# First head group in plain FP32 products, rope table waited for alone, new orders of work

## The chip, the cores and the metric

The kernel runs on the 8 cores of one Trainium2 chip, as one program with the same instructions on each; each core has two of the 16 sequences, and no data goes from core to core. The metric is the device time of the slowest core, in microseconds (us), the median over several runs.

## The reference

The input is x, 16 sequences of 256 rows and 256 columns. Four blocks follow, each added to its input:

```python
x = x + attention(layernorm(x))      # 16 query heads in 4 groups, D = 128, causal
x = x + ffn(layernorm(x))            # silu(x Wg) * (x Wu), then Wd, 1024 hidden
x = x + rwkv(layernorm(x))           # time mix, channel mix, with two more layernorms
x = x + ffn(layernorm(x))            # the same weights again

# attention
qkv = einsum('bsh,oh->bso', x, w_qkv)
q, k = layernorm(q, qn_g, qn_b), layernorm(k, kn_g, kn_b)
q = q * cos + rotate_half(q) * sin   # k in the same way
scores = q k^T / sqrt(D), masked where key > query
out = (softmax(scores) v) w_o^T
```

All of it is in FP32, and the inputs are FP32.

## The kernel before

**Split products.** A matrix product is made of three matmuls in the type fp32r (function `products`, line 207): each operand is split in a rounded part "hi" and a rest "lo" = value - hi, and hi*hi, hi*lo and lo*hi are added up in PSUM. So each operand needs two passes of an engine ahead of its product: a copy to hi (ScalarE, `act.copy`) and a subtraction to lo (VectorE or GpSimd). Weights are split in place: raw weights and their lo part share memory (`split_weights`).

**Attention.** The work is cut into 8 pairs t = (head group, sequence), in the order ORDER = (0,0), (0,1), (1,0), (1,1), (2,0), (3,0), (2,1), (3,1). Each t has three pieces u: queries of the rows 0 to 127 (u = 0), of the rows 128 to 255 (u = 1), both 512 columns wide, and keys with values of both row blocks (u = 2). For each piece `project` multiplies x^T (xT) by the group's weights (wg) into one of two banks; `moment` (VectorE) takes mean and variance of each head; `power` and `shift` (GpSimd) make 1/sigma and its product with the mean; `normalise` (ScalarE) writes qn; `first` and `second` multiply by the tables of cosine and sine, `rotate` may add the two; `turnq` transposes the result, `qhi` and `qlo` split it. Then come `scores` (three pieces: the first row block of all four heads, then two heads each of the second), `maxima` (VectorE), `exps` (ScalarE), `rinv`, `norm` (VectorE) or `even` (ScalarE), which scale the probabilities, `turnp` (transposes), `phi` and `plo`, `sums` (probabilities by values, one for each row block), `ohi` and `olo`, and `out`.

**The start.** SyncE issues the loads in this order: x of the first sequence, the identity, the query weights of group 0 in two parts k, its key and value weights in two parts, the rope table (`rope`), x of the second sequence, the weights of group 1, the mask (`low`), and so on. `lnstat` and `lnx` are the layernorm of x, `turnx` its transpose; `wghi`/`wglo` and `kvhi`/`kvlo` split the weights of group 0, `xhi`/`xlo` split x^T. `scaled` (line 1054, VectorE) scales the gain and bias rows of the rope table after a wait for both `rope` and `low` on one semaphore, and `tables` builds three tables for queries and three for keys from it. `warm.n` is n filler products of bf16 zeros without a use for the result.

**Order.** Four lists written out in the code (TENSOR_ORDER, SCALAR_ORDER, GPSIMD_ORDER, VECTOR_ORDER) say which step runs when on each engine; `name.a.b` is the step `name` with the arguments a and b. Steps named in SHARED can stand in VectorE's or in GpSimd's list. Semaphores make each step wait for its inputs, and for the readers of what it overwrites. Three banks (T) take turns for the transposes and the sums.

**After attention.** `fturn`, `up`, `down` are the FFN (n = 0, 1 first block, n = 2, 3 last block, one for each sequence) with `silu`, `gate`, `hhi`, `hlo`; `rturn`, `proj`, `rout`, `key`, `cr`, `val` are the RWKV block, with `rshift`, `diff`, `mix`, `mixhi`, `mixlo` around them.

Of the kernel before, what the change touches and what calls it, by code (L numbers as in the profile page):

```python
# [90 lines left out]
def stages_of(text):  # L91
# [10 lines left out]
    turnq.3.0 project.4.2 turnq.3.1 turnq.3.2 sums.1.1 project.5.0 turnp.2.0 scores.3.0 turnp.2.1 scores.3.1
    project.5.1 turnp.2.2 turnq.4.0 out.1 scores.3.2 turnq.4.1 project.5.2 turnq.4.2 sums.2.0 sums.2.1
    scores.4.0 turnp.3.0 scores.4.1 project.6.0 turnp.3.1 turnp.3.2 sums.3.0 project.6.1 out.2 turnq.5.0
    scores.4.2 turnq.5.1 project.6.2 sums.3.1 turnq.5.2 turnp.4.0 project.7.0 scores.5.0 turnp.4.1 turnp.4.2
    sums.4.0 out.3 scores.5.1 scores.5.2 project.7.1 turnq.6.0 sums.4.1 turnq.6.1 project.7.2 turnq.6.2
    turnp.5.0 out.4 turnp.5.1 turnp.5.2 scores.6.0 sums.5.0 sums.5.1 scores.6.1 turnq.7.0 scores.6.2 turnq.7.1
    turnq.7.2 out.5 turnp.6.0 scores.7.0 scores.7.1 turnp.6.1 fturn.0 turnp.6.2 sums.6.0 up.0.0 up.0.1
    scores.7.2 up.0.2 sums.6.1 up.0.3 turnp.7.0 down.0.0 out.6 turnp.7.1 sums.7.0 turnp.7.2 up.0.4 down.0.1
    sums.7.1 down.0.2 up.0.5 out.7 up.0.6 down.0.3 up.0.7 down.0.4 fturn.1 down.0.5 down.0.6 up.1.0 down.0.7  # L110
    up.1.1 up.1.2 up.1.3 rturn.0.0 down.1.0 up.1.4 down.1.1 down.1.2 up.1.5 down.1.3 up.1.6 up.1.7 down.1.4
# [6 lines left out]
""")
SCALAR_ORDER = stages_of("""
    wghi.0.0 xhi.0 kvhi.0 kvhi.1 wghi.0.1 wghi.1.0 xhi.1 normalise.0.0 normalise.0.1 wohi.0 vhi.0 normalise.0.2  # L120
    wghi.1.1 fwhi.0 fwhi.1 qhi.0.0 normalise.1.0 qhi.0.1 normalise.1.1 fwhi.2 qhi.0.2 vhi.1 fwhi.3 wohi.1
    normalise.1.2 wghi.2.0 wghi.2.1 exps.0.0 exps.0.1 normalise.2.0 qhi.1.0 qhi.1.1 exps.0.2 qhi.1.2
    normalise.2.1 phi.0.0 vhi.2 even.0.0 normalise.2.2 phi.0.1 exps.1.0 phi.0.2 ohi.0.0 normalise.3.0 qhi.2.0
    wghi.3.0 qhi.2.1 exps.1.1 qhi.2.2 exps.1.2 ohi.0.1 vhi.3 normalise.3.1 normalise.3.2 phi.1.0 even.1.0
    phi.1.1 exps.2.0 normalise.4.0 wghi.3.1 phi.1.2 ohi.1.0 qhi.3.0 exps.2.1 normalise.4.1 qhi.3.1 qhi.3.2
    exps.2.2 vhi.4 ohi.1.1 even.2.0 normalise.4.2 phi.2.0 exps.3.0 phi.2.1 normalise.5.0 phi.2.2 qhi.4.0 qhi.4.1
    exps.3.1 exps.3.2 qhi.4.2 normalise.5.1 vhi.5 ohi.2.0 ohi.2.1 even.3.0 phi.3.0 wohi.2 normalise.5.2 phi.3.1
    exps.4.0 phi.3.2 normalise.6.0 exps.4.1 ohi.3.0 fwhi.4 qhi.5.0 qhi.5.1 exps.4.2 normalise.6.1 ohi.3.1
    qhi.5.2 vhi.6 phi.4.0 even.4.0 normalise.6.2 phi.4.1 phi.4.2 exps.5.0 ohi.4.0 normalise.7.0 exps.5.1 qhi.6.0
    ohi.4.1 exps.5.2 qhi.6.1 qhi.6.2 phi.5.0 even.5.0 wohi.3 phi.5.1 phi.5.2 vhi.7 normalise.7.1 ohi.5.0  # L130
    exps.6.0 normalise.7.2 ohi.5.1 fwhi.5 qhi.7.0 exps.6.1 qhi.7.1 exps.6.2 qhi.7.2 phi.6.0 even.6.0 rwhi.0
    fxhi.0 exps.7.0 silu.0.0 phi.6.1 phi.6.2 hhi.0.0 ohi.6.0 silu.0.1 exps.7.1 exps.7.2 ohi.6.1 hhi.0.1 silu.0.2
    phi.7.0 even.7.0 rwhi.1 phi.7.1 ohi.7.0 hhi.0.2 phi.7.2 rwhi.2 rwhi.3 silu.0.3 silu.0.4 ohi.7.1 hhi.0.3
    hhi.0.4 silu.0.5 silu.0.6 hhi.0.5 silu.0.7 hhi.0.6 fxhi.1 hhi.0.7 rwhi.4 silu.1.0 silu.1.1 hhi.1.0 hhi.1.1
    silu.1.2 rshift.0.0 hhi.1.2 silu.1.3 hhi.1.3 silu.1.4 mixhi.0.0 hhi.1.4 mixhi.0.1 silu.1.5 rwhi.5 silu.1.6
    hhi.1.5 silu.1.7 hhi.1.6 mixhi.0.2 hhi.1.7 wexp.0 rtanh.0 rshift.1.0 ohat.0 mixhi.1.0 rwhi.6 mixhi.1.1
    mixhi.1.2 rshift.0.1 wexp.1 mixhi.0.3 rtanh.1 ksilu.0.0 ohat.1 ksilu.0.1 mixhi.0.4 khi.0.0 ksilu.0.2 khi.0.1
    khi.0.2 ksilu.0.3 ctanh.0 khi.0.3 rshift.1.1 mixhi.1.3 ksilu.1.0 khi.1.0 ksilu.1.1 khi.1.1 mixhi.1.4 fxhi.2
    ksilu.1.2 khi.1.2 ctanh.1 silu.2.0 hhi.2.0 ksilu.1.3 khi.1.3 silu.2.1 silu.2.2 hhi.2.1 hhi.2.2 silu.2.3
    hhi.2.3 silu.2.4 fxhi.3 silu.2.5 hhi.2.4 silu.2.6 hhi.2.5 silu.2.7 hhi.2.6 hhi.2.7 silu.3.0 silu.3.1 hhi.3.0  # L140
    hhi.3.1 silu.3.2 silu.3.3 hhi.3.2 hhi.3.3 silu.3.4 hhi.3.4 silu.3.5 silu.3.6 hhi.3.5 silu.3.7 hhi.3.6
    hhi.3.7
""")
GPSIMD_ORDER = stages_of("""
    lnroot.0 lnroot.1 power.0.0 shift.0.0 kvlo.0 power.0.1 shift.0.1 power.0.2 shift.0.2 first.0.0 power.1.0
    shift.1.0 rotate.0.1 power.1.1 shift.1.1 rotate.0.2 first.1.1 power.1.2 shift.1.2 second.1.1 first.1.0
    second.1.2 power.2.0 shift.2.0 rotate.1.2 fwlo.1 power.2.1 shift.2.1 second.2.0 power.2.2 first.2.1
    shift.2.2 rotate.2.1 first.2.2 power.3.0 shift.3.0 rotate.2.0 wglo.2.1 power.3.1 shift.3.1 wolo.0 power.3.2
    shift.3.2 second.3.0 first.3.1 second.3.1 power.4.0 rotate.3.0 shift.4.0 first.3.2 rotate.3.1 power.4.1
    shift.4.1 wglo.3.0 wglo.3.1 power.4.2 first.4.0 shift.4.2 rotate.4.0 first.4.1 power.5.0 rotate.4.1  # L150
# [1186 lines left out]
```

## Time and profile before

| | us |
|---|---|
| median of 3 runs | 273.59 (273.57 to 273.86) |
| the profiled execution, its own time | 273.38 |
| its span, first to last instruction, slowest core (core 2) | 271.4 |
| spans of all cores | 270.7 to 271.4 |
| mean granted TensorE clock of the cores | 0.992 to 1.000 |

| engine | busy us | share of the span |
|---|---|---|
| TensorE (PE), matmuls | 256.3 | 94% |
| VectorE (DVE) | 211.3 | 78% |
| ScalarE (ACT) | 183.4 | 68% |
| GpSimd (POOL) | 129.9 | 48% |

The page gives busy shares in 40 slices of 6.8 us, and the chain that ended last: TensorE has 72% of it, VectorE 9%, GpSimd 6%, ScalarE 4%, loads 3%. A row of a timeline has the start, the duration, the engine, the line of the kernel, the operation, the written and the read tile, and in brackets for how long the engine had stood idle and what released it. Matmuls overlap in their pipeline: the time that one costs is the distance of two starts, not its own duration.

### The profile page before, as it was taken

To read this page: it belongs to the slowest core of one execution; us is meant where nothing else is said; L and a number is where in the kernel's file an instruction comes from. 1 tells how busy PE (TensorE), PEld (TensorE's weight loads), DVE (VectorE), ACT (ScalarE), POOL (GpSimd) and SP (SyncE) were. 2 spreads that over 40 slices of the span, in tenths; PEclk is the share of its full clock that TensorE was granted. 3 is DMA by queue.
4 is the path that set the end of the run, shared out by engine and by line. 5 is a ranking of instruction groups with operands and counts; after the bars stand their busy time and mean duration, and the time that the engine had idled before them with its cause. 6 is when DMAs were issued, how large, how long until landed. Compare 5 with 4: busy or idle time off the path is not lost.

```text
span 271.3 us, 5602 instructions; the slowest of 8 cores (270.7 to 271.4 us)
## 1 busy us (share of the span) xinstructions
PE 256.3 (94%) x1904; PEld 232.9 (86%) x1904; DVE 211.3 (78%) x656; ACT 183.4 (68%) x473; POOL 129.9 (48%) x138
## 2 busy tenths in 40 slices
...
GB/s 142 318 299 323 140 42 0 5 0 2 1 4 77 0 2 1 77 4 0 82 344 83 0 2 0 1 2 0 0 2 1 2 1 2 0 0 2 41 0 39
DMA packets 5595, 13.86 MB, mean 51 GB/s; under 512 B 704, under 2 KB 2240, under 8 KB 5568
## 3 DMA queue, kind: packets, MB, share of 16 engines
...
q8 instruction: 15, 0.25, 0.4%
...
## 4 chain that ended last, share of the span: by engine, by line
PE 72%; DVE 9%; POOL 6%; ACT 4%; DMA 3%; issue 3%; SPq 2%; ACTq 0%; POOLq 0%; DVEq 0%
PE bank L207 62%; PE bank L636 4%; PE bank L663 4%; DMA low<-bf_in 3%; POOL rstd L998 1%; PE bank L591 1%; POOL m L417 1%; DVE q_stats L1039 1%; ACT qn L864 1%; PE bank L649 1%; POOL wo_lo L462 1%; POOL m L431 1%; SPq L533 1%; ACT probs L886 1%; DVE q_mv L1044 1%
## 5 line engine op out<-in xcount | busy, mean ns | idle before, releaser
L207 PE MATMUL bank<-xT_hi,fw_hi 128*128 128x256 f32 x128 | 36.4, 285 | 0.3 <-DVE xT_lo L1156 0.3
L207 PE MATMUL bank<-xT_hi,fw_lo 128*128 128x256 f32 x128 | 36.0, 282 | 0.0
L207 PE MATMUL bank<-xT_lo,fw_hi 128*128 128x256 f32 x128 | 36.0, 281 | 0.0
L501 POOL TENSOR_TENSOR f_h_lo<-f_h,f_h_hi 128x256 fp32r<-128x256 f32 x10 | 7.3, 736 | 58.8 <-ACT f_h_hi L916 58.8
L864 ACT ACTIVATE qn<-bank,minus,rstd 128x128 f32<-128x128 f32 x80 | 30.8, 475 | 5.1 <-POOL minus L993 5.1
L998 POOL TENSOR_TENSOR rstd<-qve,half 128x4 f32<-128x4 f32 (+1 forms) x24 | 24.2, 1007 | 16.7 <-DVE below L1048 16.5
L1162 DVE TENSOR_TENSOR f_h<-f_h,bank 128x256 f32<-128x256 f32 x32 | 13.3, 419 | 24.0 <-ACT f_h L911 23.8
L897 ACT ACTIVATE probs<-bank,negmax 128x128 f32<-128x128 f32 (+1 forms) x64 | 26.7, 445 | 3.8 <-PE bank L663 2.4
L911 ACT ACTIVATE f_h<-bank 128x256 f32<-128x256 f32 x32 | 12.2, 386 | 22.7 <-PE bank L207 17.2
L207 PE MATMUL bank<-wg_hi,xT_hi 128*128 128x512 f32 (+1 forms) x64 | 23.7, 370 | 4.0 <-ACT qn L864 2.6
L207 PEld LDWEIGHTS bank<-xT_hi,fw_hi 128*128 128x128 f32 x128 | 24.1, 188 | 0.8 <-DVE xT_lo L1156 0.7
L207 PEld LDWEIGHTS bank<-xT_lo,fw_hi 128*128 128x128 f32 x128 | 24.1, 188 | 0.0
L207 PEld LDWEIGHTS bank<-xT_hi,fw_lo 128*128 128x128 f32 x128 | 24.1, 188 | 0.0
L207 PE MATMUL bank<-wg_hi,xT_lo 128*128 128x512 f32 (+1 forms) x64 | 22.1, 346 | 0.0
L207 PE MATMUL bank<-wg_lo,xT_hi 128*128 128x512 f32 (+1 forms) x64 | 22.1, 345 | 0.0
L916 ACT CAST f_h_hi<-f_h 128x256 fp32r<-128x256 f32 x32 | 12.9, 407 | 13.0 <-PE bank L207 9.6
L207 PE MATMUL bank<-qT_hi 128*128 128x128 f32 (+1 forms) x64 | 20.2, 316 | 0.0
L1039 DVE BATCH_NORM_STATS2 q_stats<-bank 128x6 f32<-128x128 f32 x80 | 18.0, 283 | 1.3 <-PE bank L207 1.3
L207 PE MATMUL bank<-fw_hi,f_h_hi 128*128 128x256 f32 x64 | 18.6, 290 | 0.3 <-DVE f_h_lo L501 0.3
L446 POOL TENSOR_TENSOR m<-m 128x512 f32<-128x512 f32 (+1 forms) x15 | 17.5, 1168 | 2.2 <-DVE m L417 1.7
L207 PE MATMUL bank<-wo_hi,oT_hi 128*128 128x256 f32 x64 | 18.4, 288 | 0.0
L207 PEld LDWEIGHTS bank<-wg_hi,xT_hi 128*128 128x128 f32 x64 | 12.5, 196 | 6.8 <-ACT qn L864 4.0
...
## 6 DMA issues: line engine op xcount, KB each, us to landing
fw_raw<-w_ffn SPq DMA_DIRECT2D x6, 512.0 KB, 14.5
rw_raw<-w_rwkv SPq DMA_DIRECT2D x6, 512.0 KB, 7.0
...
wo_raw<-w_out SPq DMA_DIRECT2D x4, 512.0 KB, 7.0
x<-x_in SPq DMA_DIRECT2D x2, 256.0 KB, 5.4
wg_raw<-w_group SPq DMA_DIRECT2D x2, 256.0 KB, 5.4
rope<-rope_in SPq DMA_DIRECT2D x1, 512.0 KB, 6.3
...
```

The source lines that it names most:

```text
L207: mm = pe.matmul(out, lhs[a], rhs[b], start=first and n == 0, stop=last and n == 2, skip_group_check=True)
L446: eng.tensor_tensor(m1[:, u, 0:n], m1[:, u, 0:n], m2[:, u, 0:n], ALU.add).then_inc(split("rotate", t, u)[0], 1)
L501: eng.tensor_tensor(f_hs[1][:, d % 2, :], f_h[:, d % 2, :], f_hs[0][:, d % 2, :].bitcast(F32), ALU.subtract).then_inc(split("hlo", n, d)[0 ...
L636: return pe.matmul(o, src, ident[:, :], start=clear, stop=False, is_transpose=True, skip_group_check=True)
L663: mm = pe.transpose(bank[:, h * P:(h + 1) * P], src, ident[:, :])
L864: a = act.activation(qn[:, u, h * D:(h + 1) * D], bank[:, at:at + D], ACT.Identity, scale=rstd[:, u, h:h + 1], bias=minus[:, u, h:h + 1])
L897: a = act.activation(probs[:, u, h * keys:(h + 1) * keys], bank[:, h * keys:(h + 1) * keys], ACT.Exp, bias=negmax[:, r:r + 1], accum_out=r ...
L911: act.activation(f_h[:, t % 2, :], G[t % 2][:, 0:SEQ], ACT.Silu).then_inc(silu, 1)
L916: act.copy(f_hs[0][:, d % 2, :], f_h[:, d % 2, :]).then_inc(h_hi, 1)
L998: pool.tensor_tensor(rstd[:, u, 0:n], qve[:, u, 0:n], half[:, 0:n], ALU.pow).then_inc(rstd_ready, 1)
L1039: a = dve.bn_stats(q_stats[:, u, h, :], bank[:, at:at + D])
L1162: dve.tensor_tensor(h, h, G[t % 2][:, SEQ:2 * SEQ], ALU.mult).then_inc(h_made, 1)
```

## The change

- A plain product is one `pe.matmul` on FP32 operands instead of three on split ones. Plain are the projections of group 0 (t = 0 and 1), and the scores and sums of t = 0 only (PLAIN_SCORES, PLAIN_SUMS = 1, 1). The operands are new FP32 tiles x_full, q_full, p_full and v_full, each in the memory of the lo part of the same tile (`with_full`), and the raw weights.
- For group 0 the steps wghi.0.*, wglo.0.*, kvhi.*, kvlo.* are gone, for t = 0 also qlo.0.*, plo.0.* and vlo.0. x^T is first copied whole (`xfull`, ScalarE); its split (`xhi`, `xlo`) comes later, ahead of group 1, and `xlo` (which overwrites x_full) waits for the projections of its sequence; `xlo` may stand on GpSimd.
- Readers of plain operands and of their banks wait for the copy (turned_hi) alone, by `read_out`.
- `rope` and `low` have a semaphore each; `scaled` moves from VectorE to ScalarE and waits for `rope` alone; scores.0.0 waits for `low`.
- The layernorm semaphores of the FFN and `last_down` are merged with others that count the same kind of events.
- All four orders are new, throughout the kernel.

```diff
 def project(t, u):
                     after(pe, qn_ready, U * t + u - 1)
                     if u == 0:
-                        pe.wait_ge(turned_lo["turnx"], s + 1)
-                        for k in range(NK):
-                            pe.wait_ge(*split("wglo", g, k))
+                        if g == 0:
+                            pe.wait_ge(turned_hi["turnx"], s + 1)
+                        else:
+                            pe.wait_ge(*split("xlo", s))
+                            for k in range(NK):
+                                pe.wait_ge(*split("wglo", g, k))
                     if g == 0 and u == 2:
-                        for k in range(NK):
-                            pe.wait_ge(*split("kvlo", k))
+                        pe.wait_ge(kv_loaded, NK * 16)
...
+                            if g == 0:
+                                if u == 0:
+                                    pe.wait_ge(wg_loaded[0][k], 16)
+                                mm = pe.matmul(o, x_full[s][:, k, b * P:(b + 1) * P], wg_raw[:, 0, k, part],
+                                               start=k == 0, stop=k == NK - 1, skip_group_check=True)
+                            else:
+                                mm = products(...)
...
+        def read_out(kind, count):
+            return (turned_hi[kind], count) if count <= PLAIN[kind] else (turned_lo[kind], count - PLAIN[kind])
...
+        def x_rest(eng, s, _):
+            eng.wait_ge(x_hi, s + 1)
+            eng.wait_ge(qkv_ready, U * (s + 1))
+            eng.tensor_tensor(flat(xT[s][1][:, :, :]), flat(x_full[s][:, :, :]), ...)
...
+                def scale_norms(*_):
+                    act.wait_ge(rope_loaded, 16)
+                    act.mul(rope[:, 2:4, 0, :], rope[:, 2:4, 0, :], float(D) ** -0.5).then_inc(scaled, 1)
...
 TENSOR_ORDER
-    warm.11 turnx.0 warm.2 warm.9 project.0.0 project.0.1 warm.5 turnx.1 project.0.2 project.1.0 warm.7
-    project.1.1 turnq.0.0 turnq.0.1 project.1.2 turnq.0.2 project.2.0 scores.0.0 scores.0.1 project.2.1
-    turnq.1.0 warm.2 scores.0.2 turnq.1.1 turnq.1.2 project.2.2 turnp.0.0 scores.1.0 project.3.0 scores.1.1
-    turnp.0.1 turnp.0.2 project.3.1 sums.0.0 scores.1.2 ...
+    warm.11 warm.9 turnx.0 project.0.0 project.0.1 warm.7 warm.5 turnx.1 project.0.2 project.1.0 project.1.1
+    turnq.0.0 warm.2 project.1.2 turnq.0.1 turnq.0.2 warm.2 project.2.0 scores.0.0 turnq.1.0 scores.0.1
+    project.2.1 scores.0.2 turnq.1.1 turnq.1.2 project.2.2 turnp.0.0 scores.1.0 scores.1.1 project.3.0 turnp.0.1
+    turnp.0.2 sums.0.0 project.3.1 turnq.2.0 scores.1.2 ...
 SCALAR_ORDER
-    wghi.0.0 xhi.0 kvhi.0 kvhi.1 wghi.0.1 wghi.1.0 xhi.1 normalise.0.0 normalise.0.1 wohi.0 vhi.0 normalise.0.2
-    wghi.1.1 fwhi.0 fwhi.1 qhi.0.0 normalise.1.0 qhi.0.1 normalise.1.1 fwhi.2 qhi.0.2 vhi.1 fwhi.3 wohi.1
-    normalise.1.2 wghi.2.0 wghi.2.1 exps.0.0 exps.0.1 normalise.2.0 ...
+    xfull.0 normalise.0.0 scaled xhi.0 wghi.1.0 normalise.0.1 xfull.1 wohi.0 vhi.0 wghi.1.1 normalise.0.2 fwhi.0
+    wghi.2.0 normalise.1.0 wghi.2.1 fwhi.1 qhi.0.0 normalise.1.1 vhi.1 qhi.0.1 qhi.0.2 wohi.1 normalise.1.2
+    fwhi.2 exps.0.0 normalise.2.0 exps.0.1 qhi.1.0 qhi.1.1 xhi.1 ...
 GPSIMD_ORDER
-    lnroot.0 lnroot.1 power.0.0 shift.0.0 kvlo.0 power.0.1 shift.0.1 power.0.2 shift.0.2 first.0.0 power.1.0
-    shift.1.0 rotate.0.1 power.1.1 shift.1.1 rotate.0.2 first.1.1 power.1.2 shift.1.2 second.1.1 first.1.0
-    second.1.2 power.2.0 shift.2.0 rotate.1.2 fwlo.1 power.2.1 shift.2.1 second.2.0 ...
+    lnroot.0 power.0.0 shift.0.0 lnroot.1 power.0.1 shift.0.1 power.0.2 shift.0.2 second.0.0 power.1.0 shift.1.0
+    wglo.1.0 power.1.1 shift.1.1 xlo.0 power.1.2 shift.1.2 rotate.1.0 second.1.2 power.2.0 shift.2.0 rotate.1.2
+    fwlo.1 power.2.1 shift.2.1 xlo.1 ...
 VECTOR_ORDER
-    lnstat.0 lnx.0 xlo.0 wglo.0.0 wglo.0.1 kvlo.1 lnstat.1 moment.0.0 lnx.1 scaled moment.0.1 tables.1 xlo.1
-    tables.0 moment.0.2 vlo.0 second.0.0 moment.1.0 first.0.1 rotate.0.0 second.0.1 moment.1.1 second.0.2
-    wglo.1.0 first.0.2 wglo.1.1 qlo.0.0 second.1.0 moment.1.2 qlo.0.1 qlo.0.2 vlo.1 moment.2.0 maxima.0.0
-    rotate.1.1 maxima.0.1 rotate.1.0 first.1.2 wglo.2.0 moment.2.1 rinv.0.0 maxima.0.2 qlo.1.0 qlo.1.1 norm.0.0 ...
+    lnstat.0 lnx.0 moment.0.0 lnstat.1 moment.0.1 lnx.1 tables.1 tables.0 moment.0.2 first.0.1 first.0.0
+    moment.1.0 second.0.2 second.0.1 rotate.0.0 wglo.1.1 moment.1.1 first.0.2 rotate.0.1 second.1.0 rotate.0.2
+    moment.1.2 first.1.0 second.1.1 first.1.1 vlo.1 moment.2.0 maxima.0.0 first.1.2 wglo.2.0 rotate.1.1 rinv.0.0
+    maxima.0.1 moment.2.1 maxima.0.2 qlo.1.0 norm.0.0 ...
```

In the RWKV block the steps around the second half of the channel mix stand so in VectorE's list:

```diff
-    gate.1.7 mixlo.0.2 floor.0 fadd.1 rstat.1 gr.0 ryhat.1 ge.0 o.0 diff.1.0 orest.0 mix.1.0 mix.1.1 mixlo.1.0
-    yadd.0 mix.1.2 yhat.0 floor.1 mixlo.1.2 diff.0.1 mix.0.3 mixlo.0.3 gr.1
+    mixlo.0.2 gate.1.7 mixlo.0.1 hlo.1.7 floor.0 fadd.1 rstat.1 gr.0 ryhat.1 ge.0 o.0 diff.1.0 mix.1.0 orest.0
+    mixlo.1.0 mix.1.1 yadd.0 mix.1.2 yhat.0 floor.1 diff.0.1 mix.0.3 mixlo.0.3 gr.1
```

## Rows read from the trace of the kernel before

**Rows 1.** The windows of core 2, busy us of each engine, clock, DMA, by stage of the kernel

```profile
core 2: us, PE busy (x) PEld busy (x) DVE busy (x) ACT busy (x) POOL busy (x), PEclk, DMA share, GB/s
0.00:43.20 43.20, 34.33 (x184) 24.08 (x184) 34.81 (x143) 28.24 (x65) 25.28 (x36) 0.96 0.66 198
43.20:188.00 144.80, 144.40 (x1095) 135.14 (x1096) 124.88 (x370) 116.89 (x322) 89.57 (x86) 1.00 0.12 32
188.00:205.00 17.00, 14.02 (x101) 11.40 (x100) 15.58 (x51) 9.93 (x24) 6.11 (x6) 1.00 0.00 1
205.00:265.50 60.50, 60.50 (x511) 60.44 (x512) 34.20 (x93) 27.61 (x62) 8.97 (x11) 1.00 0.02 6
```

**Rows 2.** The chain of waits around 43 us: start us, us, what

```profile
42.53 0.61 DVE probs L1128
...
43.19 0.65 PE bank L663 x4
```

**Rows 3.** Timeline, 0 to 14 us: start us, us, engine, line, operation [idle before <-releaser]

```profile
7.56 0.58 ACT L840 CAST xT_hi<-bank 128x512 fp32r<-128x512 f32 x1 [1.05 <-PE bank L591]
...
8.40 0.71 ACT L823 CAST wg_hi<-wg_raw 128x256 fp32r<-128x256 f32 x2 [0.25 <-DMA wg_raw<-w_group]
...
10.50 0.47 PE L207 MATMUL bank<-wg_hi,xT_hi 128*128 128x512 f32 x1 [0.60 <-DVE wg_lo L452]
...
11.75 0.42 DVE L1059 BATCH_NORM_STATS2 ln_stats<-x 128x6 f32<-128x256 f32 x1 [1.06 <-issue]
...
12.90 0.89 DVE L1039 BATCH_NORM_STATS2 q_stats<-bank 128x6 f32<-128x128 f32 x4
```

**Rows 4.** DMA issues: tiles, queue, count, KB each, median us to landing

```profile
wg_raw<-w_group SPq DMA_DIRECT2D x2, 256.0 KB, 4.7
...
rope<-rope_in SPq DMA_DIRECT2D x1, 512.0 KB, 6.7
...
low<-bf_in SPq DMA_DIRECT2D x1, 64.0 KB, 9.1
```

**Rows 5.** Timeline, 14 to 43 us, DVE, POOL and ACT

```profile
14.55 1.10 POOL L998 TENSOR_TENSOR rstd<-qve,half 128x4 f32<-128x4 f32 x1 [0.79 <-DVE below L1048]
...
16.13 1.51 ACT L864 ACTIVATE qn<-bank,minus,rstd 128x128 f32<-128x128 f32 x4
...
19.27 0.41 DVE L392 TENSOR_TENSOR tabA<-rope 128x256 f32<-128x256 f32 x1
...
20.73 0.49 DVE L400 TENSOR_TENSOR tabC<-tabC,m 128x128 f32<-128x128 f32 x2
...
26.34 0.88 DVE L1039 BATCH_NORM_STATS2 q_stats<-bank 128x6 f32<-128x128 f32 x4
...
33.63 0.88 DVE L1039 BATCH_NORM_STATS2 q_stats<-bank 128x6 f32<-128x128 f32 x4
...
35.23 0.69 DVE L1113 TENSOR_REDUCE negmax<-bank 128x4 f32<-128x512 f32 x1
...
42.45 0.68 DVE L1128 TENSOR_TENSOR probs<-probs,rinv 128x512 f32<-128x512 f32 x1
```

**Rows 6.** Timeline, products of TensorE at two levels of the clock

```profile
18.93 0.41 PE L207 MATMUL bank<-wg_hi,xT_lo 128*128 128x256 f32 x1
...
19.14 0.41 PE L207 MATMUL bank<-wg_hi,xT_hi 128*128 128x256 f32 x1
...
29.75 0.28 PE L207 MATMUL bank<-wg_lo,xT_hi 128*128 128x256 f32 x1
...
29.87 0.28 PE L207 MATMUL bank<-wg_hi,xT_lo 128*128 128x256 f32 x1
```

**Rows 7.** Windows inside the first stage, columns as in the first group

```profile
17.70:21.20 3.50, 3.50 (x14) 3.38 (x15) 3.43 (x12) 2.44 (x5) 0.58 (x2) 0.51 1.04 390
```

**Rows 8.** Window 40 to 50 us, columns as in the first group

```profile
40.00:50.00 10.00, 9.38 (x69) 8.38 (x68) 9.73 (x39) 9.31 (x32) 9.92 (x10) 1.00 0.01 3
```

More of the change, by code:

```diff
@@ L49 @@
 NT = len(ORDER)
-SHARED = ("kvlo", "wglo", "wolo", "fwlo", "rwlo", "mixlo", "orest", "klo", "hlo", "diff", "xyadd", "tables", "first",
+SHARED = ("xlo", "wglo", "wolo", "fwlo", "rwlo", "mixlo", "orest", "klo", "hlo", "diff", "xyadd", "tables", "first",
           "second", "biased", "rotate")
@@ L102 @@
[L102 to L111, printed above, removed]
@@ L125 @@
[L125 to L134, printed above, removed]
```

246 lines of the change are left out of this document (135 added, 111 removed).

## The prediction

> **What bounds the kernel now.** I read the stages first [rows 1]. From 43.2 to 188.0 us TensorE is busy 144.4 of 144.8 us, and from 205.0 to 265.5 us all the time: these stages last as long as their products. Two stretches are not like that. In the first 43.2 us TensorE is busy 34.3 us, part of that with filler products (warm), and in 188.0 to 205.0 us, the first half of the RWKV block, 14.0 of 17.0. The chain of waits then shows how the first stretch ends [rows 2]: VectorE scales the first probabilities (norm.0.0) until 43.14, and at 43.19 their transpose (turnp.0.0) starts; behind it stands nothing but TensorE. So the first stretch is a race to turnp.0.0, and whatever brings that transpose earlier moves the rest, unless products are added behind it. What runs in the race is told by the timelines [rows 3, 5]: VectorE is hardly ever free between 12.9 and 43 us, with TensorE, ScalarE and GpSimd waiting for it in turn. The profiled run took 273.38 us for a span of 271.4; the median of the runs is 273.59, which is 0.2 more. I make the sum on the profiled run and add that 0.2.
>
> **The price of a plain product.** No plain FP32 product is in the trace. A split product is three matmuls, each 0.12 us per 256 columns at the full clock (starts 29.75 and 29.87) [rows 6], so about 0.23 us a matmul and 0.69 us a product of 512 columns. The low bound of a plain one is a single such matmul, 0.23 us. For the high side: two operands in two halves have four partial products, of which the kernel now computes three; all four make 0.91 us; the same four at half the clock (0.21 us per 256 columns, starts 18.93 and 19.14 [rows 6]) make 1.7 us. I take 0.91, since plain FP32 keeps the low-by-low part that the split leaves out. The Trainium skill (FP8 and Floating Point Precision, TensorE Precision Notes) says that true FP32 takes four passes, all four partial products, so it speaks against plain products on a saturated TensorE; no row here shows it, and by it the sum is the same as mine. Plain instead of split thus costs 0.22 us more per 512 columns: 12 such units in the projections of t = 0 and 1, 3 in scores.0.*, 3 in sums.0.*.
>
> **The start, part by part.** I follow the new orders with the durations of the rows. *First projection.* Now the copy xT_hi of turnx.0 starts at 7.56, the casts of the k and v weights take ScalarE from 8.40, the last weight rest comes after them, and project.0.0 starts at 10.50 [rows 3]. The plain form needs only the copy xfull.0 and the loaded weights (issued at 1.7 and 2.2, landing after a median of 4.7 [rows 4], thus by about 7.5). The nine warm products now ahead of turnx.0 push it 0.3 later, so project.0.0 starts at 8.45, ends at 10.3, project.0.1 at 12.2. *VectorE.* moment.0.0 runs 10.45 to 12.0 (12.90 now [rows 3]); lnstat.1 can't go earlier than its data at 11.75 [rows 3] and ends at 13.15; moment.0.1 ends at 14.75, lnx.1 at 15.45. GpSimd's root (1.1 us) and ScalarE's normalise (1.5 us) [rows 5] put normalise.0.0 at 13.4 to 14.95, then scaled to 15.4. *Tables.* They now run to 21.22: two of 1.95 us (19.27 to 21.22 is the second) [rows 5]. From 15.45 they end at 19.35, and moment.0.2 at 20.3. Nearly 2 us are won here, from five VectorE steps that are gone (xlo.0, xlo.1, wglo.0.0, wglo.0.1, kvlo.1: 3.1 us) and from scaled, which moves to ScalarE.
>
> *The rope wait.* The old wait covered both tables; low was issued at 6.0 and landed 9.1 us later, at 15.1, rope at 3.6 plus 6.7 = 10.3 [rows 4]. As ScalarE reaches scaled only at 14.95, waiting for rope alone is worth 0 to 0.15 us; I take 0.
>
> *From there to turnp.0.0*, again in VectorE's order (0.65 us a 512-column step, 0.34 a 256-column one, 1.55 a moment of four heads): first.0.1 and first.0.0 to 21.6, moment.1.0 to 23.15, four steps and wglo.1.1 to 25.7, moment.1.1 from 25.7 (26.34 now), four rope steps to 29.25, moment.1.2 to 30.25, first.1.0, second.1.1, first.1.1 and vlo.1 to 32.55, moment.2.0 from 32.55 (33.63 now), maxima.0.0 at 34.1 (35.23 now) [rows 5]. The lead thus shrinks from 2 to 1.1 us, because VectorE now does rope steps that GpSimd did. It grows again: exps.0.0 at 34.8 instead of 36.5, then first.1.2, wglo.2.0, rotate.1.1, rinv.0.0, maxima.0.1, moment.2.1, maxima.0.2 and qlo.1.0 end at 40.3, for qlo.0.* (1.6 us) and vlo.0 are gone. norm.0.0 begins at 40.3 instead of 42.45 [rows 5]. The lead at turnp.0.0 is 2.2 us. TensorE's own work fits under it: project.1.1 is ready at 24.2 and wanted at 25.7, scores.0.0 at 33 and wanted at 34.1. So the extra 15 x 0.22 = 3.3 us of plain projections and scores cost nothing, as long as the clock is full; without that cover they would cost up to 3.3.
>
> **Behind turnp.0.0.** sums.0.0 and sums.0.1 are three units in the saturated stage: 3 x 0.22 = +0.7 us. VectorE loses plo.0.* (3 x 0.65) there and gains wolo.0 and rope steps, GpSimd gains xlo.1 (1.3 us) for a rope step, ScalarE gains xhi.1 (0.55); all are read beside a busy TensorE, price 0, but GpSimd is busy 9.9 and VectorE 9.7 of 10 us there [rows 8], so the bound above is 1.3 us. New waits: xlo waits for the projections of its own sequence (it overwrites x_full); queued behind it on GpSimd stand power.1.2 and power.2.2, and its count has been reached well before (project.0.2 at 17.7, project.1.2 at 28; xlo.0 at 28.7). The merged semaphores (f_v, f_r, f_x, last_down) count the same events: 0. In 188 to 205 us VectorE gives mixlo.1.2 (0.75 us) to GpSimd and takes nothing, but the ScalarE copy behind it, mixhi.0.3, stays where it was, and orest.0 comes 0.8 later behind mix.1.0 while the sum of steps up to yadd.0 is unchanged: I take 0, with -0.3 to +0.8. SyncE's order of loads is unchanged, nothing is moved past anything on its queue.
>
> Sum: 273.38 - 2.2 + 0.7 = 271.9 on the profiled run, 272.1 against the median.
>
> **Rivals.** *Cheaper products, fuller lead* (0.15). If a plain product cost two matmuls (0.46 us), sums.0.* would save 0.7 instead of costing it, and the start would win 0.3 more (no more, for lnstat.1 waits for its data at 11.75): 273.59 - 2.5 - 0.7 = 270.4. Nothing in the rows speaks for fewer than four parts.
>
> *The lead is given back* (0.15). With xlo.1 and xhi.1 in the queues, GpSimd or ScalarE becomes the bound in 40 to 50 us [rows 8] and TensorE waits 1.3 us: 273.4. For it: the load there. Against it: the work taken off VectorE.
>
> *Slower: TensorE's clock falls during the plain projections* (0.19). It was granted 0.51 of full from 17.7 to 21.2, the lower level of 1.2 GHz [rows 7], after TensorE had been idle from 15.6 to 17.69. By my replay it now pauses from 17.7 to 19.0, 20.9 to 22.25 and 24.1 to 24.9, and the fillers warm.7 and warm.5 are spent earlier. At half the clock a plain projection lasts 3.6 instead of 1.8 us, so moment.1.0 starts at 22.8 instead of 21.6, and moment.1.2 at 31.1 instead of 29.25; scores.0.0 adds 0.9. The lead is gone by 2.7: 272.1 + 2.7 = 274.8. It decides from the point where more than one projection of t = 1 runs at the low clock; one alone is mostly covered (0.5 us). The Trainium skill (TensorE: Matmul & The Clock Gate, Part 4) says that transposes don't count as activity for the clock, which would make the pauses around turnx.1 and turnq.0.0 longer and this case likelier; the rows can't part a transpose from a pause.
>
> My forecast has 0.51 (0.6 us to either side of 272.1). Faster by over 0.2% (0.55 us, about what can be told from no change) are the forecast and the first rival: 0.66. Within it lies the lead given back: 0.15. Slower: 0.19. The range reaches from 270.3 to 274.5: the cheap products at the low end, most of the slow clock at the high one.
>
> **What would show it.** project.0.0 near 8.5 and a four-matmul length of 0.9 us per 512 columns; tables ending near 19.4; norm.0.0 near 40.3 and turnp.0.0 near 41.0; TensorE saturated from there, with sums.0.* 0.7 us longer; clock 1.00 from 15 to 30 us; 188 to 205 us as long as before. I am wrong if the clock falls there, if TensorE idles over 1 us between 41 and 188, or if plain products take another length.

## The result and the profile after

| | before | changed kernel |
|---|---|---|
| median of the undisturbed runs | about 273.5 us | about 274.3 us |
| profiled run | 273.38 us, span 271.4 | 274.26 us, span 272.3 |
| spans of the eight cores | 270.7 to 271.4 us | 270.3 to 272.3 us |

The ratio is 1.0039, 95% interval 1.0023 to 1.0055: slower by about 1 us where I had forecast faster by 1.5. (In some runs of nearly every kernel here some cores of a die are granted a lower clock for a long stretch and the run takes about 291 us; all ratios leave these out, and where a kernel below has no ratio, too few of its runs were free of it, and I read its undisturbed cores.)

The page of the changed kernel, slowest core:

```profile
span 272.3 us, 5538 instructions; the slowest of 8 cores (270.3 to 272.3 us)
...
PE 257.7 (95%) x1877; PEld 229.9 (84%) x1877; DVE 204.6 (75%) x640; ACT 186.4 (68%) x474; POOL 126.7 (47%) x142
...
PE   8987999999999999999996999999789999999995
...
PEclk9997999999999999999999999999999999999999
```

VectorE has 6.7 us less work than before and TensorE 1.4 more. A slice is 6.8 us. TensorE has a dip in the slice that starts at 143 us, which the kernel before does not have, and its clock has one in the slice that starts at 20 us. First the same stages as in [rows 1], of core 2, columns as there:

```profile
0.00:43.20 43.20, 37.04 (x183) 23.72 (x184) 32.79 (x144) 29.23 (x71) 26.55 (x37) 1.00 0.63 198
43.20:188.00 144.80, 142.30 (x1076) 132.24 (x1076) 121.78 (x358) 118.48 (x319) 81.80 (x84) 1.00 0.10 32
188.00:205.00 17.00, 13.72 (x100) 11.12 (x99) 15.47 (x49) 10.45 (x24) 6.76 (x8) 1.00 0.00 1
205.00:265.50 60.50, 60.50 (x514) 60.50 (x513) 33.37 (x88) 27.89 (x63) 11.74 (x15) 1.00 0.02 6
```

The second line is the news: TensorE idles 2.5 us between 43.2 and 188 where it idled 0.4. Core 2 is also the fastest core of this run. Its timeline at the start, against [rows 2, 3, 5]:

```profile
7.38 0.60 PE L597 MATMUL bank<-ident,xhat 128*128 128x128 f32 x4
...
8.65 3.70 PE L621 MATMUL bank<-wg_raw,xT_full 128*128 128x512 f32 x8 [0.68 <-ACT xT_full L864]
...
12.19 2.75 PE L829 MATMUL bank<-idle 128*128 128x512 bf16 x12
...
18.89 0.49 DVE L406 TENSOR_TENSOR tabC<-tabC,m 128x128 f32<-128x128 f32 x2
...
21.45 0.88 DVE L1069 BATCH_NORM_STATS2 q_stats<-bank 128x6 f32<-128x128 f32 x4
...
25.33 0.88 DVE L1069 BATCH_NORM_STATS2 q_stats<-bank 128x6 f32<-128x128 f32 x4
...
33.51 0.68 DVE L1134 TENSOR_REDUCE negmax<-bank 128x4 f32<-128x512 f32 x1
...
39.25 0.68 DVE L1149 TENSOR_TENSOR probs<-probs,rinv 128x512 f32<-128x512 f32 x1
...
39.98 0.66 PE L682 MATMUL bank<-ident,probs 128*128 128x128 f32 x4
```

Four plain products (project.0.0 and 0.1) go from 8.65 to the filler behind them at 12.19: 0.885 us each. turnp.0.0 starts at 39.98 where it was at 43.19: a lead of 3.2 us. Yet on the same core fturn.0, the first transpose of the feed-forward, starts 2.5 us earlier than before, out.6 1.2, fturn.1 0.65 and the last product ends 0.7 earlier. The lead is spent, most of it between fturn.0 and fturn.1.

The slowest core is core 5, and there the accounts are these (start of each named stage, us; "before" is core 2, the slowest of that profile):

| stretch | before | core 5 after | difference |
|---|---|---|---|
| start to turnp.0.0 | 43.19 | 41.89 | -1.3 |
| turnp.0.0 to fturn.0 | 94.90 | 95.63 | +0.7 |
| fturn.0 to fturn.1 | 28.78 | 30.60 | +1.8 |
| fturn.1 to the last product | 101.37 | 101.44 | +0.1 |

That makes 1.3; the tail behind the last product is 0.4 shorter, and the span is 0.9 longer.

The second and third rows don't hold quite the same products. The new order has the four transposes turnp.6.2 (0.44 us) ahead of fturn.0, the old one behind it. For equal work the two differences are +0.3 and +2.2. From turnp.0.0 to fturn.1 both kernels do the same stages. There TensorE idles 2.8 us on core 5 for 0.4 before, and without its idle time the changed kernel is only 0.2 us longer.

**Where the 1.8 us are.** The PE waits of core 2 between 136 and 156 us (engine, line, releaser: total, times, longest):

```profile
PE bank L204 <- DVE oT_lo L1109: 1.4, 1, 1.4
PE bank L204 <- DVE f_h L1183: 1.0, 1, 1.0
```

The kernel before waited 0.3 us in this seam between attention and feed-forward. ScalarE's timeline of the same core shows what the two VectorE steps stood behind:

```profile
138.86 1.28 ACT L941 ACT_TABLE_LOAD   x1
140.15 0.39 ACT L941 ACTIVATE f_h<-bank 128x256 f32<-128x256 f32 x1
140.56 1.28 ACT L927 ACT_TABLE_LOAD   x1
...
142.89 1.28 ACT L941 ACT_TABLE_LOAD   x1
144.19 0.38 ACT L941 ACTIVATE f_h<-bank 128x256 f32<-128x256 f32 x1
144.59 1.28 ACT L927 ACT_TABLE_LOAD   x1
...
146.80 0.58 ACT L864 CAST oT_hi<-bank 128x512 fp32r<-128x512 f32 x1
```

The new order of ScalarE here is silu.0.0, exps.7.1, silu.0.1, exps.7.2. Silu and exponential need different tables, so each change of function loads one: four here and a fifth at 151.03, where the kernel before, with exps.7.0 silu.0.0 ... silu.0.1 exps.7.1 exps.7.2, has three. silu.0.1 comes at 144.19, its product with the up part (f_h) lets TensorE go on at 145.08, 1.03 us late; ohi.6.1 comes at 146.80 behind the fourth load and exps.7.2, and out.6 starts 1.39 late at 148.16. The Trainium skill (ScalarE: Activation LUTs, Table sets: the hidden batching unit) says to batch activations by table set; the trace agrees, with 1.28 us a load. The same page (What ACT_TABLE_LOAD costs) puts the load at 1283 ns and adds a drain of about 1380; the first is what the rows show, the second isn't in them: the load at 138.86 follows a cast that ran from 138.24 for 0.60 us, and the silu at 140.15 starts 1.29 us after its load began. Batching alone does not decide it: e1 below batches the most and is slower than the change.

**Where the rest of the lead is.** Windows of core 5 after, columns as above:

```profile
22.00:24.00 2.00, 0.05 (x1) 0.05 (x1) 1.93 (x11) 1.00 (x3) 1.92 (x3) 1.00 0.97 299
24.00:26.00 2.00, 2.00 (x3) 0.92 (x4) 2.00 (x6) 1.84 (x3) 1.80 (x4) 0.60 1.04 332
26.00:28.00 2.00, 2.00 (x7) 1.10 (x6) 1.26 (x5) 2.00 (x5) 2.00 (x1) 0.55 0.93 346
28.00:30.00 2.00, 2.00 (x13) 1.72 (x12) 1.92 (x12) 1.60 (x3) 1.29 (x2) 1.00 0.35 143
```

TensorE stands still for 2 us ahead of project.1.1, which waits for a bank (its timeline: 2.03 us, released by the normalise of t = 0 on ScalarE), and then the clock is at 0.60 and 0.55, mostly the lower level of 1.2 GHz. project.1.1 takes 3.38 us there and 1.98 on core 2, which has the same pause of 2.03 us and keeps its clock. VectorE, hardly ever free in this stretch, is free for 0.7 us of the third window. Core 5 is the only core of this profile whose clock falls.

Core 3, whose span is only 0.1 us shorter, has the full clock in all these windows and another loss. Its rows, and behind them the same two of core 2:

```profile
25.28 1.05 ACT L855 CAST fw_hi<-fw_raw 128x1024 fp32r<-128x1024 f32 x1 [1.89 <-DMA fw_raw<-w_ffn]
28.52 1.99 PE L621 MATMUL bank<-wg_raw,xT_full 128*128 128x256 f32 x8 [1.79 <-ACT qn L893]
```

```profile
22.77 1.04 ACT L855 CAST fw_hi<-fw_raw 128x1024 fp32r<-128x1024 f32 x1
26.28 1.99 PE L621 MATMUL bank<-wg_raw,xT_full 128*128 128x256 f32 x8 [0.25 <-ACT qn L893]
```

The cast is fwhi.0, the first one of the feed-forward weights. On core 3 it waits 1.89 us for its load from memory. Behind it in ScalarE's list stands normalise.1.0, and project.1.2 waits for that. In the kernel before ScalarE came to fwhi.0 at 24.2 to 25.0 us, and no core waited there; now it is ready for it at 22.7 to 23.9 us, on some cores before the load has landed.

From project.0.0 to turnp.0.0 core 3 takes 32.4 us, core 5 32.0, the six others 31.3 to 31.4. Apart from that, turnx.0 starts at 7.3 to 8.6 us over the cores (6.4 to 6.9 before): the twenty filler products now ahead of it hold it back more on some cores than on others.

### The profile page after: what moved, and what is told of

It reads as the page before. It is cut to its first block, busy times and chain, and to the rows that moved or that the text cites. A ratio compares the mean times of both kernels' runs of the same rounds, so it can differ in the third digit from the quotient of the medians.

```text
span 272.3 us, 5538 instructions; the slowest of 8 cores (270.3 to 272.3 us)
## 1 busy us (share of the span) xinstructions
PE 257.7 (95%) x1877; PEld 229.9 (84%) x1877; DVE 204.6 (75%) x640; ACT 186.4 (68%) x474; POOL 126.7 (47%) x142
## 4 chain that ended last, share of the span: by engine, by line
PE 74%; DVE 11%; ACT 9%; issue 3%; POOL 1%; ACTq 0%; DVEq 0%; POOLq 0%
PE bank L204 58%; PE bank L650 5%; PE bank L682 3%; PE bank L829 3%; PE bank L621 2%; DVE q_stats L1069 2%; PE bank L597 1%; ACT probs L927 1%; PE bank L663 1%; PE bank L691 1%; ACT L927 1%; ACT L941 1%; ACT qn L893 1%; POOL rstd L1028 1%; DVE q_mv L1074 1%
## 5 line engine op out<-in xcount | busy, mean ns | idle before, releaser
L1028 POOL TENSOR_TENSOR rstd<-qve,half 128x4 f32<-128x4 f32 (+1 forms) x24 | 24.8, 1035 | 18.8 <-DVE below L1078 18.6
L507 POOL TENSOR_TENSOR f_h_lo<-f_h,f_h_hi 128x256 fp32r<-128x256 f32 x11 | 8.1, 737 | 50.5 <-ACT f_h_hi L946 50.5
L1183 DVE TENSOR_TENSOR f_h<-f_h,bank 128x256 f32<-128x256 f32 x32 | 13.4, 418 | 19.4 <-ACT f_h L941 19.2
L204 PE MATMUL bank<-fw_lo,f_h_hi 128*128 128x256 f32 x64 | 18.1, 282 | 0.0
L204 PE MATMUL bank<-wo_hi,oT_lo 128*128 128x256 f32 x64 | 18.0, 281 | 0.0
L204 PE MATMUL bank<-wo_lo,oT_hi 128*128 128x256 f32 x64 | 18.0, 281 | 0.0
L204 PE MATMUL bank<-fw_hi,f_h_lo 128*128 128x256 f32 x64 | 18.0, 281 | 0.0
L491 POOL TENSOR_TENSOR mix_lo<-mixf,mix_hi 128x256 fp32r<-128x256 f32 x10 | 7.1, 734 | 23.1 <-ACT mix_hi L966 23.1
```

The costliest lines, as they stand in the source:

```text
L204: mm = pe.matmul(out, lhs[a], rhs[b], start=first and n == 0, stop=last and n == 2, skip_group_check=True)
L1028: pool.tensor_tensor(rstd[:, u, 0:n], qve[:, u, 0:n], half[:, 0:n], ALU.pow).then_inc(rstd_ready, 1)
L1183: dve.tensor_tensor(h, h, G[t % 2][:, SEQ:2 * SEQ], ALU.mult).then_inc(h_made, 1)
```

## The experiments

Theory T says that the alternating table loads cost the seam its time; its rival O, that it is the other new orders there, or the earlier arrival. Theory C says that the pauses of TensorE ahead of project.1.0 and 1.1 let the clock fall; its rival S, that the fillers ahead of turnx.0 make the start long. The load that fwhi.0 waits for was in none of the theories, and no run takes that wait away; the traces of the runs show what it costs.

**e1, e2, e3: one cause each.**

```diff
-    ... ohi.6.0 silu.0.0 exps.7.1 silu.0.1 exps.7.2 ohi.6.1 ...            (ScalarE)
+    ... ohi.6.0 exps.7.1 exps.7.2 silu.0.0 silu.0.1 ohi.6.1 ...
-    rinv.7.0 norm.7.0 olo.6.0 gate.0.0 maxima.7.2 fwlo.2 ...               (VectorE)
+    rinv.7.0 norm.7.0 olo.6.0 maxima.7.2 gate.0.0 fwlo.2 ...
```

> The changed kernel, with exps.7.1 and exps.7.2 ahead of silu.0.0 and silu.0.1 on ScalarE and maxima.7.2 ahead of gate.0.0 on VectorE, so that ScalarE loads a function table once there instead of five times. Theory T (table loads): TensorE's stalls ahead of out.6 (1.4 us) and in up.0.3 (1.0 us) come from the extra loads of 1.28 us each; the stretch from fturn.0 to fturn.1 shrinks from 30.6 to at most 28.8 us, and the time falls by about 2 us, from 274.3 to 272.3. Rival O (order of products): up.0.2 and up.0.3 ahead of out.6 or the weight rests ahead of olo.6.1 on VectorE are the cause; then the stretch stays at 30 us or more and the time within 0.5 us.

Ratio 1.0123 (1.0097 to 1.0149), profiled 276.44 us: one load instead of five, and slower than the change. The windows of core 1 show it:

```profile
142.00:144.00 2.00, 2.00 (x13) 1.69 (x13) 1.34 (x3) 0.62 (x3) 0.00 (x0) 1.00 0.46 128
144.00:146.00 2.00, 0.53 (x5) 0.29 (x3) 0.00 (x0) 1.97 (x5) 0.00 (x0) 1.00 0.02 6
...
148.00:150.00 2.00, 2.00 (x11) 2.00 (x11) 2.00 (x5) 1.96 (x6) 0.00 (x0) 0.50 0.00 0
```

silu.0.0 now stands behind exps.7.2, which waits for the last maxima, and comes at 145.7. TensorE is idle for most of 2 us in one piece, and on seven cores the clock falls behind it: fturn.0 to out.6 takes 13.6 us there and 12.1 on core 2, which keeps its clock. On core 2 the stretch from fturn.0 to fturn.1 is 30.0 us, 0.6 shorter than in the change, for four table loads less. The two slowest cores, 0 and 5, were late already: they start turnp.0.0 at 43.1 us (41.9 at the latest in the change), after 2.0 us of waiting for the load of fwhi.0 and a clock of 0.60 to 0.69 behind it. So the forecast of theory T (272.3) failed, and the number of loads alone is not what counts, but how late silu.0.0, silu.0.1 and ohi.6.1 come. T needed a sharper test (e8, e7).

```diff
-    ... turnx.1 project.0.2 project.1.0 project.1.1
+    ... turnx.1 project.0.2 warm.4 project.1.0 warm.6 project.1.1
```

> The changed kernel, with 4 filler products in TensorE's pause ahead of project.1.0 and 6 in the pause ahead of project.1.1. Theory C (clock): the cores whose clock fell to about half in 24 to 28 us (cores 3 and 5 of the profiled run) lost 1.0 us from project.0.0 to turnp.0.0; with the pauses filled no core's clock falls there, the distance project.0.0 to turnp.0.0 is 31.4 us on all cores, and the slowest core wins about 1 us: 273.3. Rival S (start): the spread of the cores comes from the fillers ahead of turnx.0; then the time stays at 274.3, within 0.3.

Profiled 273.93 us, ratio 1.0034 (1.0011 to 1.0057). In the profile all eight cores reach turnp.0.0 at 40.4 to 41.0 us (40.0 to 41.9 in the change) and keep the full clock; core 5's windows now:

```profile
22.00:24.00 2.00, 1.27 (x6) 0.54 (x5) 1.92 (x13) 1.14 (x3) 1.88 (x3) 1.00 1.05 328
24.00:26.00 2.00, 2.00 (x9) 0.99 (x9) 2.00 (x4) 1.63 (x3) 1.84 (x3) 1.00 0.97 272
26.00:28.00 2.00, 1.74 (x11) 1.18 (x10) 1.92 (x13) 2.00 (x6) 2.00 (x1) 1.00 0.99 326
```

(Core 3, which the expectation names beside core 5, had its loss from the load.) C is right on the mechanism of core 5: in no profile with these fillers (e2, e4, e5, e6, e9) does the clock of an undisturbed core fall behind the two filled pauses. They don't help against the load: core 7 waits 1.74 us for it at fwhi.0 and takes 32.2 us from project.0.0 to turnp.0.0 at the full clock, where the others take 31.3. On the time e2 brought 0.3 us in the profiled run, for the 1 us of C, and nothing that the interval tells from the change: most of the timed runs lie in two heaps, at 273.7 and at 275.2 to 275.6 (the changed kernel has a few at 275.1 to 275.8 too), and the seam, untouched here, still has its 2.4 us of idle time. What makes the upper heap I have no profile of.

```diff
-    warm.11 warm.9 turnx.0 project.0.0 ...
+    warm.11 warm.4 turnx.0 project.0.0 ...
```

> The changed kernel, with 4 instead of 9 filler products right ahead of turnx.0. Rival S (start): turnx.0 begins at 7.3 to 8.6 us on the eight cores because the 20 fillers run partly at the low clock, while its data are there at about 6.9; with five fewer it begins at 6.9 to 7.5, everything behind it moves by 0.5 to 1.1 us and the time is about 273.5. Theory C alone: the fillers hold the clock, so fewer of them let it fall in the first projections, and the time is 274.3 or more.

Profiled 275.05 us, ratio 1.0060 (1.0026 to 1.0094). turnx.0 starts at 6.5 to 7.1, earlier as S said, but turnp.0.0 at 39.7 to 42.7. All eight cores now wait at fwhi.0, for 0.6 to 2.2 us, and on cores 1 and 2 the clock falls besides. What the earlier start brings is taken back by the load and the clock; S falls as an explanation of the time.

**e4: e1, e2 and e3 together.**

> The three edits together: one table load, fillers in the pauses, a shorter start. If the causes add up (T 2.0, C 1.0, S 0.8 us), the time is about 270.5, some 3 us less than before. If one of them hides behind another, it is nearer to 271.5.

Profiled 276.82 us, ratio 1.0068 (1.0035 to 1.0101). It carried e1's seam with it, and e3's start; 270.5 to 271.5 had been expected.

**e8 and e11: the silus side by side.** One pair of stages exchanged in the changed kernel:

```diff
-    ... ohi.6.0 silu.0.0 exps.7.1 silu.0.1 exps.7.2 ohi.6.1 ...
+    ... ohi.6.0 silu.0.0 silu.0.1 exps.7.1 exps.7.2 ohi.6.1 ...
```

> The changed kernel with one swap on ScalarE: silu.0.1 goes ahead of exps.7.1, so that the function table changes three times instead of five between the last exps and the silus; VectorE's and TensorE's orders stay. e1 had taken all the loads but one away, and yet silu.0.0 came later there (145.7 instead of 140.2 us), because it stood behind exps.7.2 and so behind maxima.7.2. Theory T (table loads, two of 1.28 us ahead of ohi.6.1): silu.0.1 runs at 141 us, exps.7.2 ends at about 144.4 instead of 146.8, out.6 starts 2 to 2.6 us earlier, and the stretch from fturn.0 to fturn.1 shrinks from 30.6 to about 28.5 us on a core at full clock; time 272 to 273. Rival O (order of TensorE and VectorE around out.6): the stretch stays at 30 us or more.

> The changed kernel with silu.0.1 ahead of exps.7.1 once more, for its ratio. Theory T: the slowest core gains the 2.4 us that the stretch from fturn.0 to out.6 gained, where the start is as in the changed kernel: 271.9 to 272.9, a ratio of 0.994 to 0.998 to the kernel before. Theory O (only the order of arrival in one profile, not the loads, made that stretch short): 274.0 to 274.8.

e8 gave single times of 272.66 and 272.91 us; e11 the ratio 0.9946 (0.9918 to 0.9974), and 271.89 and 272.52 as its lowest times. On the undisturbed cores of both profiles fturn.0 to out.6 takes 10.1 us (12.5 in the change), fturn.0 to fturn.1 28.2 (30.6). The kernel before has 11.3 and 28.8, but with turnp.6.2 (0.44 us) in both stretches and down.0.0 (0.80) in the first; without them its seam is 10.1 us too, so e8's is as short as it was and not shorter. Everything else of the new orders stays, so O falls and T stands: this one exchange is worth 2.4 us on the chain, more than the whole loss.

The start, untouched in e1, e8 and e11, is no better than in the change. These profiles, with e2, e5 and e9, which add fillers to it, show on their undisturbed cores what the wait at fwhi.0 does to the stretch from project.0.0 to turnp.0.0. At the full clock and with a wait up to 1.2 us it takes 31.3 to 31.7 us, with 1.6 to 1.9 us of wait 32.1 to 32.5. With 2.0 us and more it takes 34.1 to 36.7, and there the clock falls too, at 28 to 32 us, on all but one core (core 2 of e5: 3.06 us of wait, full clock, 34.5 us). In the profile of the change no core came to 2 us.

**e7: the reverse, in the kernel before.**

```diff
-    ... ohi.6.0 silu.0.1 exps.7.1 exps.7.2 ohi.6.1 ...
+    ... ohi.6.0 exps.7.1 silu.0.1 exps.7.2 ohi.6.1 ...
```

> The kernel before with only ScalarE's order around gate.0.0 and up.0.* changed as the changed kernel has it: exps.7.1 ahead of silu.0.1 in place of behind it, so that exponentials and silus alternate and ScalarE loads its table five times in this stretch, not three. Theory T (the loads that alternate cost the seam between attention and feed-forward its time): the seam from fturn.0 to out.6 is longer than the 11.3 us of before, between 0.5 (half a load shows, as 1.25 us did for two in the changed kernel) and 2.5 us (both loads of 1.28 us show); the time is 274.0 to 276, and everything ahead of the seam is unchanged. Theory O (the seam was long because the changed kernel brought its work earlier or in another order on VectorE and GpSimd): seam 11.3, time 273.4 to 273.7.

Ratio 1.0113 (1.0088 to 1.0137), 3.1 us slower; both theories had less, T by 1 us. The seam (fturn.0 to out.6) went from 11.3 to 13.8 us on five cores and to 14.9 on cores 0, 3 and 5. PE waits and windows of core 0, the slowest:

```profile
PE bank L207 <- DVE f_h L1162: 1.8, 1, 1.8
...
148.00:150.00 2.00, 0.60 (x5) 0.60 (x6) 1.07 (x4) 1.97 (x3) 0.00 (x0) 1.00 0.00 0
150.00:152.00 2.00, 2.00 (x13) 2.00 (x12) 0.88 (x3) 1.99 (x7) 0.00 (x0) 0.54 0.00 0
152.00:154.00 2.00, 2.00 (x13) 2.00 (x12) 1.89 (x4) 1.97 (x4) 0.00 (x0) 0.60 0.03 8
```

Two table loads of 1.28 us make the 2.5 us that every core shows; on this core TensorE's idle time is followed by a clock of 0.54 and 0.60, which is the other 1.1. Half of that is won back behind out.6: up to fturn.1 the loss is 2.8 us at the full clock and 3.4 on the three cores. Core 4, at the full clock here, ends as late as core 0 (275.0 and 275.1 us), as it starts turnp.0.0 at 44.4 us for 43.8.

**e10: the pause of the kernel before, filled.**

```diff
-    ... warm.5 turnx.1 project.0.2 project.1.0 warm.7
+    ... warm.5 turnx.1 warm.8 project.0.2 project.1.0 warm.7
```

> The kernel before with eight filler products more, between turnx.1 and project.0.2, in the 2.08 us pause after which its clock stood at about half. Theory C (the pause lets the clock fall, but what falls there is covered by VectorE in the kernel before): clock 0.9 or more from 18 to 22 us on all cores, turnp.0.0 within 0.3 us of the 42.6 to 43.4 of before, time 273.1 to 273.6. Rival (the start of before loses as much to the clock as the slowest cores of the changed kernel do, so that the same cure brings both kernels the same): turnp.0.0 1 us or more earlier, time 272.3 to 272.6.

Ratio 1.0006 (0.9985 to 1.0026). Window 18 to 22 us of core 2, first of the kernel before, then of e10:

```profile
18.00:22.00 4.00, 4.00 (x18) 3.64 (x17) 3.85 (x16) 2.72 (x6) 0.28 (x2) 0.61 1.04 367
```

```profile
18.00:22.00 4.00, 3.29 (x19) 2.64 (x20) 3.93 (x13) 2.57 (x6) 0.68 (x2) 1.00 0.95 279
```

The clock is full on all eight cores and turnp.0.0 starts at 42.8 to 43.7 us, as late as before (42.6 to 43.4). In the kernel before the low clock is free, within what these runs can tell: VectorE is busy 3.85 of 4 us meanwhile. In the changed kernel the same kind of pause costs 0.7 us on core 5, and 0.7 to 0.9 on the cores of e1, e8 and e11 where the clock falls at 24 to 28 us: one plain projection runs at the low clock, and VectorE runs out of work.

**e5: the wait for both tables again**, on top of e2's fillers:

```diff
+                    act.wait_ge(low_loaded, 16)
```

> One part undone, on top of the filler products of e2: scaled waits for the mask table (low) as well as for rope. ScalarE reaches it at about 15.1 to 16.3 us, after normalise.0.0, and low lands at about 15 us: 0 to 0.3 us by my reckoning, the time of e2. If the wait for rope alone carried part of the 3 us that turnp.0.0 comes earlier, turnp.0.0 moves by more than 0.5 us.

No ratio; on the undisturbed cores 3, 5 and 7 project.0.0 to turnp.0.0 takes 31.3 us, as without the wait. ScalarE reaches scaled at 16.32 on core 5 with the wait and at 16.31 in the change: there it is worth nothing, as predicted. On core 2, which starts project.0.0 at 8.45 us, scaled does stand 0.90 us for low, and VectorE 0.59 us for scaled; what that costs in the end can't be told, as the load of fwhi.0 comes 3.06 us late on the same core. The other undisturbed cores, 2, 4 and 6, take 32.5 to 34.5 us, with 1.8 to 3.1 us of wait at fwhi.0.

**e6: scores and sums of t = 0 split again**, on top of e2's fillers (the projections stay plain; the rounded parts and remainders of t = 0 are back, with qlo.0.*, vlo.0 and plo.0.* put into VectorE's list):

```diff
-PLAIN = {"turnx": NSEQ, "turnq": 3 * 1, "turnp": 3 * 1, "sums": 0}
-PLAIN_SCORES, PLAIN_SUMS = 1, 1
+PLAIN = {"turnx": NSEQ, "turnq": 0, "turnp": 0, "sums": 0}
+PLAIN_SCORES, PLAIN_SUMS = 0, 0
```

> One part undone, on top of the filler products of e2: scores and sums of t = 0 are split products again, with qlo.0.*, plo.0.* and vlo.0 put back on VectorE. By my price of a plain product the two sums then take 2.05 instead of 2.65 us of TensorE, but VectorE has 1.95 us of plo in the stretch of 40 to 50 us and 2.3 us more ahead of norm.0.0, so turnp.0.0 comes 1 to 2 us later than in e2 (40.4 to 41.0) and the time is 0.5 to 1.5 us above that of e2. Rival: VectorE's lead is slack, turnp.0.0 stays and the time falls by 0.7 us.

No ratio; the cores that were undisturbed have spans of 276.9 to 280.1 us (271.3 to 271.9 in e2). turnp.0.0 starts at 42.3 to 43.8 instead of 40.4 to 41.0, and from there to fturn.0 it takes 99.2 us and more instead of 95.6. Window 50 to 60 us of core 0:

```profile
50.00:60.00 10.00, 6.90 (x37) 5.93 (x36) 8.85 (x33) 5.59 (x17) 7.59 (x7) 0.71 0.00 1
```

That is 5 us and more where 0.5 to 1.5 had been expected. The orders around are the new ones, with the steps put where I judged them to fit, and these cores lose some clock as well, so it is the price of the split in this order and not the least that it could be. In this order the plain form is the cheaper one; another placing of the steps was not tried.

**e9: e8's exchange and e2's fillers.**

> The swap of e8 and the filler products in the two pauses of the start (e2, which had turnp.0.0 at 40.4 to 41.0 us on all cores). If the table loads and the clock in the first stage are the two causes, the slowest core ends at about 266 us of its span instead of 269.6, and the time is about 271, 2.5 less than before. If the idle time at the seam only moves elsewhere, 273.5.

Ratio 0.9902 (0.9866 to 0.9937), profiled 271.13 us, spans of 267.9 to 269.1 us: faster than both kernels, by 2.7 us than the one before and by 3.1 (profiled runs) to 3.7 (ratios) than the changed one. Only two of its runs were undisturbed, 271.13 and 272.06 us. Its ScalarE timeline in the seam (core 2) and its PE wait:

```profile
139.37 0.60 ACT L864 CAST oT_hi<-bank 128x512 fp32r<-128x512 f32 x1
139.99 1.28 ACT L941 ACT_TABLE_LOAD   x1
141.28 0.38 ACT L941 ACTIVATE f_h<-bank 128x256 f32<-128x256 f32 x1
141.98 0.38 ACT L941 ACTIVATE f_h<-bank 128x256 f32<-128x256 f32 x1 [0.32 <-PE bank L204]
142.38 1.28 ACT L927 ACT_TABLE_LOAD   x1
...
145.49 0.60 ACT L864 CAST oT_hi<-bank 128x512 fp32r<-128x512 f32 x1
```

```profile
PE bank L204 <- DVE oT_lo L1109: 0.2, 1, 0.2
```

ohi.6.1 (145.49) comes 6.1 us behind the oT_hi ahead of the first load, where it took 8.6 in the change (138.24 to 146.80): two loads less.

## Why the prediction was wrong

- *The price of a plain product*: right. 0.885 us per 512 columns for an estimate of 0.91, by the four partial products. The rival of cheaper products falls. The term for sums.0.* was too large: on core 2 sums.0.1, two products, takes 1.71 us (52.22 to 53.93) where it took 1.47 (54.83 to 56.30), so my estimate for the three is +0.4 and not +0.7. That turnp.0.0 to fturn.0 grew by just 0.7 is a coincidence, since turnp.6.2 moved into it.
- *The start*: the mechanism is right and the size was short. On the undisturbed core 2 tables end at 19.4 (forecast 19.35), moment.1.0 begins at 21.45 (21.6), moment.1.1 at 25.3 (25.7), maxima.0.0 at 33.5 (34.1), norm.0.0 at 39.25 (40.3), turnp.0.0 at 39.98 (41.0). The lead was 3.2 us for 2.2 there, and 1.3 on the slowest core against the slowest one of before.
- *The rope wait*: 0, as forecast, by e5, except on one core that came to scaled early. *188 to 205 us*: 0 within 0.1, as forecast.
- *"The nine warm products now ahead of turnx.0 push it 0.3 later"*: mis-sized. Against the range of before it is 0.9 to 1.7 us, and project.0.0 starts at 8.6 to 9.9 instead of 8.45. On core 2, the smaller value, nothing is lost by it; core 5 starts 1.2 us behind it and stays behind.
- *"As long as the clock is full"*: this condition failed on one of eight cores. I gave the clock 0.19 as a case of its own for the whole kernel. But the slowest core sets the time, so a fall on any one counts, and in this profile it was the slowest. It cost 0.7 us there (32.0 for 31.3), a quarter of the 2.7 I had priced: one product at the low clock, not three.
- *normalise.1.0 and project.1.2 on time*: the forecast has no term for the loads that ScalarE's casts wait for; it says only that their order is unchanged. But a lead of 2 us brings ScalarE to fwhi.0 before its load has landed. That cost core 3 1.0 us here, and 2.8 us and more on the worst cores of e1, e5, e8 and e11.
- *"All are read beside a busy TensorE, price 0"*: this is the step that failed and turned the sign. The stage had 2.8 us of idle TensorE for 0.4, 2.4 of them in the seam. The prediction took the stage from 43.2 to 188 as saturated because the row of before showed it busy, and summed the work moved on each engine. The order of functions on ScalarE within it I did not go through. There the new order alternates silu and exponential, two loads of 1.28 us more; e8 takes them out and gains 2.4 us, e7 puts them into the kernel before and loses 3.1.

By its parts on the slowest core the forecast was -2.2 + 0.7 and the outcome -1.3 + 0.7 + 1.8 - 0.3 for the rest. With the two extra table loads taken away and the pauses filled (e9) the profile has 271.13 us for the forecast 271.9. That it comes so near is in part luck. On its core 2 turnp.0.0 starts 2.1 us earlier (forecast 2.2), from there to fturn.1 it takes only 0.2 us more (forecast 0.7), and the tail behind the last product is 0.4 us shorter, which the forecast did not have. The rival "the lead is given back" named GpSimd and ScalarE in 40 to 50 us as its place. Its sort was right and its place was not.
